# Adapter kernel on one core: warming matmuls, the place of the last down product, and the last pair's ub term

### What does this kernel compute?

```python
B, S, D, H, C = 64, 64, 256, 64, 128            # x: (B, S, D), conditions: (B, C), float32
dg = conditions @ down_gamma                     # (B, H)
db = conditions @ down_beta
ug = conditions @ up_gamma                       # (B, D)
ub = conditions @ up_beta
w_down = down_project[None] * dg[:, None, :] + db[:, None, :]
down = einsum('bsd,bdh->bsh', x, w_down)
act  = relu(down)
w_up = up_project[None] * ug[:, None, :] + ub[:, None, :]
up   = einsum('bsh,bhd->bsd', act, w_up)
out  = x + (up + x)                              # 2*x + (act @ up_project)*ug + sum_h(act)*ub
```

### What was edited?

Three things are changed, and the sizes of the groups are not. (1) Six warming matmuls run on a tile that VectorE fills with ones as its first instruction, so they don't wait for the identity matrix; the five ahead of the transpose of cond and the two ahead of the coefficient rows are gone. (2) TensorE makes the down product of group 9 right behind that of group 8, ahead of the up products of groups 7 and 8; VectorE's scaling, GpSimd's addition of halves and ScalarE's relu of group 9 move forward with it. (3) GpSimd and ScalarE no longer make the ub term of pair 15: VectorE adds sum * ub in PSUM with two instructions of 128x256, then adds 2x, and the last store waits for that.

```diff
--- before.py
+++ after.py
@@ -18,7 +18,9 @@
 NG = len(SIZES)
 FIRST = [sum(SIZES[:g]) for g in range(NG + 1)]
 MAXP = max(SIZES)
-WARM = (5, 2)
+NP = FIRST[NG]
+LAST = NP - 1
+WARM = 6
 
 
 def adapter_kernel(nc, x, cond, down_project, down_gamma, down_beta,
@@ -52,6 +54,7 @@
         ones = sbuf("ones", [P, H])
         up_sb = sbuf("up_sb", [P, D + 1])
         ident = sbuf("ident", [P, P])
+        warm_sb = sbuf("warm_sb", [P, P])
         table_warm = sbuf("table_warm", [P, 1])
         coef = sbuf("coef", [P, 2, P])
         ugb = sbuf("ugb", [P, 2, D])
@@ -75,6 +78,7 @@
         out_done = sem("out_done")
         zeroed = sem("zeroed")
         ident_ready = sem("ident_ready")
+        warm_ready = sem("warm_ready")
         ones_ready = sem("ones_ready")
         table_ready = sem("table_ready")
         condT_ps_ready = sem("condT_ps_ready")
@@ -93,6 +97,7 @@
         act_sum_ready = sem("act_sum_ready")
         ub_part_ready = sem("ub_part_ready")
         ug_part_ready = sem("ug_part_ready")
+        ub_added = sem("ub_added")
         resid_ready = sem("resid_ready")
         out_ready = sem("out_ready")
 
@@ -115,7 +120,10 @@
 
             for g in range(NG):
                 tiles = tiles_of(FIRST[g], SIZES[g])
-                sp.wait_ge(out_ready, FIRST[g + 1])
+                if g < NG - 1:
+                    sp.wait_ge(out_ready, FIRST[g + 1])
+                else:
+                    sp.wait_ge(resid_ready, NP)
                 sp.dma_start(out_rows[:, tiles, :], out_sb[:, tiles, :]).then_inc(out_done, 16)
             sp.wait_ge(out_done, 16 * NG)
 
@@ -143,10 +151,12 @@
 
             add_down(0)
             add_down(1)
-            for s in range(NG):
+            for s in range(NG - 1):
                 add_ub(FIRST[s])
-                if s + 2 < NG:
+                if s + 2 < NG - 1:
                     add_down(s + 2)
+                if s == NG - 4:
+                    add_down(NG - 1)
                 for n in range(FIRST[s] + 1, FIRST[s + 1]):
                     add_ub(n)
 
@@ -195,19 +205,24 @@
             move_xT(1)
             relu(0)
             move_xT(2)
-            for s in range(NG):
+            for s in range(NG - 2):
                 move_sum(FIRST[s])
                 if s + 3 < NG:
                     move_xT(s + 3)
                 for n in range(FIRST[s] + 1, FIRST[s + 1]):
                     move_sum(n)
-                if s + 1 < NG:
-                    relu(s + 1)
+                relu(s + 1)
+                if s == NG - 3:
+                    relu(NG - 1)
                 for n in range(FIRST[s], FIRST[s + 1]):
                     scale_ub(n)
+            move_sum(LAST - 1)
+            move_sum(LAST)
+            scale_ub(LAST - 1)
 
         @block.vector
         def _(dve):
+            nc.vector.memset(warm_sb[:, :], 1.0).then_inc(warm_ready, 1)
             nc.vector.memset(ones[:, :], 1.0).then_inc(ones_ready, 1)
             nc.vector.memset(up_sb[:, D:D + 1], 1.0).then_inc(ones_ready, 1)
 
@@ -249,29 +264,42 @@
                                                in1=up_ps[:, n % 2, :, 0:D],
                                                op0=ALU.mult, op1=ALU.add).then_inc(resid_ready, 1)
 
+            def add_ub(n):
+                dve.wait_ge(act_sum_ready, n + 1)
+                for j in range(2):
+                    nc.vector.scalar_tensor_tensor(out=up_ps[:, n % 2, j, 0:D], in0=ugb[:, 1, :],
+                                                   scalar=act_sum[:, n % 4, j:j + 1], in1=up_ps[:, n % 2, j, 0:D],
+                                                   op0=ALU.mult, op1=ALU.add).then_inc(ub_added, 1)
+                dve.wait_ge(ub_added, 2)
+
             scale_down(0)
             move_ugb()
             scale_down(1)
-            for s in range(NG):
+            for s in range(NG - 2):
                 pairs = range(FIRST[s], FIRST[s + 1])
-                early = s + 2 < NG and SIZES[s + 2] < MAXP
                 for n in pairs:
                     multiply_ug(n)
-                if early:
-                    scale_down(s + 2)
+                if s == NG - 4:
+                    scale_down(NG - 2)
                 for n in pairs:
                     add_x(n)
-                if s + 2 < NG and not early:
+                if s < NG - 4:
                     scale_down(s + 2)
+                if s == NG - 4:
+                    scale_down(NG - 1)
+            multiply_ug(LAST - 1)
+            multiply_ug(LAST)
+            add_x(LAST - 1)
+            add_ub(LAST)
+            add_x(LAST)
 
         @block.tensor
         def _(pe):
             mm = nc.tensor.matmul
+            pe.wait_ge(warm_ready, 1)
+            for _ in range(WARM):
+                mm(down_ps[:, 0, 0:P], warm_sb[:, :], warm_sb[:, :], start=True, stop=True)
             pe.wait_ge(ident_ready, 1)
-
-            def keep_warm(times):
-                for _ in range(times):
-                    mm(down_ps[:, 0, 0:P], ident[:, :], ident[:, :], start=True, stop=True)
 
             def cond_transpose():
                 pe.wait_ge(cond_in, 16)
@@ -341,10 +369,8 @@
                                   start=True, stop=True)
                     last.then_inc(up_ps_ready, 1)
 
-            keep_warm(WARM[0])
             cond_transpose()
             transpose_x(0)
-            keep_warm(WARM[1])
             coef_rows()
             down(0)
             transpose_x(1)
@@ -352,8 +378,10 @@
             for s in range(NG):
                 if s + 2 < NG:
                     transpose_x(s + 2)
-                if s + 1 < NG:
+                if s + 1 < NG - 1:
                     down(s + 1)
+                if s == NG - 3:
+                    down(NG - 1)
                 up(s)
 
 
```

### Where does the old version spend its time?

How to read it: one execution, slowest core, us unless ns; L and a number is a source line. 1 busy time by engine, 2 the same in 40 slices (tenths; PEclk the granted TensorE clock), 3 DMA queues, 4 the chain that set the end, 5 groups by cost and what they waited for, 6 DMA issues and landing times.

```text
span 46.7 us, 1063 instructions
## 1 busy us (share of the span) xinstructions
PE 35.2 (75%) x377; PEld 25.2 (54%) x377; DVE 27.8 (60%) x47; ACT 28.4 (61%) x70; POOL 26.7 (57%) x32
## 2 busy tenths in 40 slices
PE   0699999979999999999999999999639632500000
PEld 0797898268866738748748758658425420200000
DVE  1002004251755739989989989999697796565000
ACT  0390500708097486689999999689597693837000
POOL 3200000300300952943998998998998999994900
PEclk9999999999999999999999999999999999965555
DMA  0398989999999744032000820901902806419632
GB/s 0 90 273 260 278 282 338 281 295 362 411 400 409 298 179 153 4 142 83 14 0 0 362 88 7 414 35 49 400 0 102 348 0 253 190 56 404 235 125 100
DMA packets 3972, 9.00 MB, mean 193 GB/s; under 512 B 960, under 2 KB 1408, under 8 KB 3968
## 3 DMA queue, kind: packets, MB, share of 16 engines
q1 hardware_dynamic: 3584, 8.75, 51.3%
q10 hardware_dynamic: 384, 0.20, 1.8%
HBM read 4.75 MB, written 4.19 MB: 192 GB/s over the span
## 4 chain that ended last, share of the span: by engine, by line
PE 25%; POOL 18%; issue 13%; DMA 12%; ACT 12%; SPq 6%; POOLq 3%; DVE 3%; ACTq 1%
DMA x_sb<-in_x 12%; POOL out_sb L141 11%; PE down_ps L322 10%; PE up_ps L340 10%; ACT ub_part L191 8%; POOL down_sum L134 7%; PE xT_ps L305 5%; DVE up_ps L242 3%; POOLq L35 3%; SPq L114 3%; ACT act L175 2%; SPq L108 2%; SPq L111 1%; SPq L110 1%; ACTq L35 1%
## 5 line engine op out<-in xcount | busy, mean ns | idle before, releaser
L141 POOL TENSOR_TENSOR out_sb<-out_sb,ub_part 128x512 f32<-128x512 f32 x16 | 20.4, 1273 | 6.8 <-ACT ub_part L191 6.5
L191 ACT ACTIVATE ub_part<-ugb,act_sum 128x256 f32<-128x256 f32 x32 | 13.8, 495 | 0.0
L340 PE MATMUL up_ps<-up_sb,act 64*128 64x257 f32 x64 | 9.7, 411 | 4.0 <-DVE out_sb L248 2.4
L134 POOL TENSOR_TENSOR down_sum<-scaled 128x256 f32<-128x256 f32 (+1 forms) x10 | 6.2, 621 | 10.1 <-DVE scaled L228 10.1
L167 ACT ACTIVATE xT<-xT_ps 128x1024 f32<-128x1024 f32 (+1 forms) x10 | 8.5, 854 | 5.5 <-PE xT_ps L305 5.5
L248 DVE SCALAR_TENSOR_TENSOR out_sb<-x_sb,up_ps 128x512 f32<-128x512 f32 x16 | 10.7, 682 | 1.4 <-ACT act_sum L182 1.4
L242 DVE TENSOR_TENSOR up_ps<-up_ps,ugb 128x512 f32<-128x512 f32 x16 | 10.6, 696 | 1.4 <-PE up_ps L340 1.3
L340 PEld LDWEIGHTS up_ps<-up_sb,act 64*128 64x128 f32 x64 | 5.3, 185 | 7.8 <-ACT act L175 7.2
L322 PE MATMUL down_ps<-xT,dp_sb 128*64 128x256 f32 (+1 forms) x80 | 9.3, 353 | 0.0
L322 PE MATMUL down_ps<-xT,ones 128*64 128x256 f32 (+1 forms) x80 | 8.6, 336 | 0.0
L228 DVE TENSOR_TENSOR scaled<-down_ps,coef 128x512 f32<-128x512 f32 (+1 forms) x10 | 5.8, 585 | 4.4 <-PE down_ps L322 4.0
(11 more groups left out here) (16 smaller groups left out, 5.8 us busy)
## 6 DMA issues: line engine op xcount, KB each, us to landing
x_sb<-in_x SPq DMA_DIRECT2D x6, 512.0 KB, 8.0
out<-out_sb SPq DMA_DIRECT2D x6, 512.0 KB, 2.6
x_sb<-in_x SPq DMA_DIRECT2D x4, 256.0 KB, 6.9
out<-out_sb SPq DMA_DIRECT2D x4, 256.0 KB, 2.0
up_sb<-in_L_cond_up_project ACTq DMA_DIRECT2D x2, 64.0 KB, 3.4
up_cond<-in_L_cond_up_gamma SPq DMA_DIRECT2D x1, 128.0 KB, 3.5
up_cond<-in_L_cond_up_beta SPq DMA_DIRECT2D x1, 128.0 KB, 4.3
dp_sb<-in_L_cond_down_project SPq DMA_DIRECT2D x1, 64.0 KB, 2.9
```

The costliest lines, as they stand in the source:

```text
L134: nc.gpsimd.tensor_tensor(down_sum[:, g % 2, 0:cols], scaled[:, g % 2, 0:cols], scaled[:, g % 2, cols:2 * cols], ALU.add).then_inc(down_su ...
L141: nc.gpsimd.tensor_tensor(out_sb[:, tiles, :], out_sb[:, tiles, :], ub_part[:, n % 4], ALU.add).then_inc(out_ready, 1)
L191: nc.scalar.activation(ub_part[:, n % 4, j, :], ugb[:, 1, :], ACT.Copy, scale=act_sum[:, n % 4, j:j + 1]).then_inc(ub_part_ready, 1)
L340: last = mm(up_ps[:, n % 2, j, 0:D + 1], act[rows, g % 2, n - FIRST[g], :], up_sb[rows, :], start=True, stop=True)
```

### What were the times without the change?

| | us |
|---|---|
| median of 3 runs | 49.15 (48.75 to 49.82) |
| the profiled execution, its own time | 48.89 |
| span of the profiled execution | 46.7 |
| TensorE matmul busy | 35.2 (75%) |
| GpSimd busy | 26.7 (57%) |
| ScalarE busy | 28.4 (61%) |
| VectorE busy | 27.8 (60%) |

### Did it help?

The edit saved 2.9% of the run time.

| | before | changed |
|---|---|---|
| median of 4 runs, us | 49.11 (48.75 to 49.82) | 47.68 (47.45 to 48.37) |
| profiled execution, us | 48.89 | 47.71 |
| its span, us | 46.7 | 45.7 |

The ratio is 0.971, with a 95% interval of 0.964 to 0.978: faster by 1.4 us. The two profiled executions differ by 1.18 us and their spans by 1.0 us, less than the medians; so what follows accounts for about 1.0 us of span.

The account below looks back on a forecast made before the run. Head bound by the load of x, counted as zero; GpSimd sets the tail's end. 42.4 + 2.6 + up to 0.3 = 45.0 to 45.3 us for 46.7; 49.15 - 1.4 = 47.8 us, range 47.1 to 48.6 us.

Parts of the forecast that it names:

- its sum: Tail: 42.4 + 2.6 + up to 0.3 = 45.0 to 45.3 us in place of 46.7 us, 1.4 us less.
- The prediction had 42.4 and 42.1 us: Tail: GpSimd ends pair 14 at about 42.4 us, VectorE ends pair 15 near 42.1 us.
- The head counted as zero: Head: bound by the load of x until 9.64 us, so removing or advancing warming matmuls moves nothing behind it.
- The step that missed: End of tail: two 256 KB stores issued some 0.4 us apart; 2.6 us for 512 KB plus up to 0.3 us.
- The strongest way to the other side: Head: TensorE idles waiting for x, its clock falls; costs about 3 us, ending near 50.5 us; slower by over 2% 0.07.
- The weaker way: Tail: ScalarE does relu 9 ahead of the ub parts of pairs 12 and 13, leaving GpSimd waiting some 0.5 us.

### Why was the prediction right, and which of its steps missed?

The prediction said 47.8 us (47.1 to 48.6), from the tail alone; measured were 47.68 us against 49.11 us before, ratio 0.971. The direction and the size were right, but its sum left out the time between the landing of the last store and the end of the span, and it didn't foresee the fall of the clock in the tail.

- **Main cause: GpSimd no longer makes the last addition, and VectorE has its input early enough to make it instead.** Before, GpSimd ended at 44.25 us, behind 0.59 us of waiting for ScalarE and 1.26 us for pair 15. Now it ends with pair 14 at 42.43 us, and VectorE ends pair 15 at 42.12 us. The prediction had 42.4 and 42.1 us. The second of these is in part luck: it came with up products slowed by a lower clock, which the prediction didn't expect, and in an execution without that fall VectorE ended 0.67 us earlier, counted from group 7's up products.
- **Both parts are needed, shown by undoing each.** Counted from the start of the up products of group 7 (pairs 12 and 13), the last engine ended at 9.60 us before and 7.90 us after the change. With the early down product but GpSimd's addition kept it ended at 8.97 us; with VectorE's addition but the old order of products, at 8.93 us. Alone they save 0.63 and 0.67 us, together 1.70 us. The first alone removes GpSimd's wait and leaves its 1.26 us; the second alone leaves VectorE waiting for the relu of group 9, which GpSimd's halves release only behind the ub term of pair 12. The times of the two, 0.972 and 0.984 of the kernel before, have intervals of about 0.01 either way, so the order of size comes from the traces.
- **The head counted as zero: held within the span, in every trace but one.** The transposes of group 2 wait for x (9.64 us before, 9.53 us after), and the up products of group 7 start 25.0 us behind that landing, with the old warming and with the new. Starting the coefficient rows earlier moved nothing behind it. The time with the old warming put back, 0.975 (0.958 to 0.992), agrees, but is too wide to prove it.
- **The step that missed is the time behind the engines' end.** The prediction put 2.6 us there, the landing time of 512 KB, and up to 0.3 us on top. Its last store did land about 2.9 us behind GpSimd's end: it was issued 0.41 us behind, because SyncE first issues the store of pair 14 (each takes 0.33 to 0.45 us of SyncE), and landed 2.5 us later. But the span ends 0.4 us after that landing. The kernel before has the same 0.4 us: its last store was issued at 44.28 us and landed 2.0 us later, at 46.3 us, while the prediction read the end of the span, 46.7 us, as the landing. So the term was 3.27 us and not 2.6 to 2.9.
- **What the engines gained and what went back.** The engines end 1.82 us earlier, and the time behind them grew from 2.45 to 3.27 us, so 0.82 us went back: 0.38 us by the later issue of the last store and the rest by its slower landing, as two stores of 256 KB share the DMA engines (373 GB/s from 43.35 to 44.70 us). The 512 KB store ahead of them is not the cause here, as its bytes had ended when theirs began (90 GB/s from 43.10 to 43.35 us). With the store of pair 14 left out, the span ended 10.16 us behind the start of group 7's up products, and with it 10.89, 11.17 (the changed kernel) and 11.68 us behind in three executions. But without it the last store waits for VectorE alone, and VectorE ended 0.68 us earlier there than in the changed kernel, as the clock stayed up. So the second store costs time, but how much isn't fixed: between 0.3 and 1.5 us.
- **Between the last bytes and the landing** the changed kernel spends some 0.6 us: the bytes stream until 44.7 us, and the last store lands at 45.3 us. The Trainium skill, "DMA: Bandwidth & Descriptors", section "Anatomy of one DMA — SWDGE (gpsimd) path", says of its path that completion is reported only when the last byte is confirmed in its target memory. These stores are issued by SyncE, not on that path, but the trace agrees with it. The same section puts one transfer on its path at about 2.0 us plus its bytes over 436 GB/s. By that a lone 256 KB store would be 2.6 us, an estimate; the one of SyncE in the trace before took 2.0 us, and the measurement decides.
- **Not foreseen: TensorE's clock fell in the tail.** With the last down product moved forward, TensorE idles 1.56 us ahead of the last two pairs. The clock then fell to the lower level (1.2 GHz), and their up products took 1.98 us; in an execution with the same idle time in which the clock stayed up they took 1.30 us. ScalarE makes the ub part of pair 14 only behind the sum of pair 15, so GpSimd waited 0.21 us. With the clock up GpSimd ended 0.24 us earlier relative to group 7. Keeping TensorE busy with nine extra matmuls kept the clock at 1.0 but ran 2.27 us, longer than the gap, and gave GpSimd back only 0.09 us.
- **Why the total still fitted.** The forecast span was 45.0 to 45.3 us and the measured one 45.7 us, 1.0 us less than before instead of 1.4 (the sum took the smaller end of its own 1.4 to 1.7). The medians moved by 1.43 us. Of the difference, 0.22 us is that the profiled execution of before (48.89 us) lay below its median (49.11 us), and 0.03 us that the one of after lay above its own: scatter of single executions. Another 0.18 us lies outside the spans (2.19 us before, 2.01 us after), and that is no scatter: in 22 further executions of the kernel before, whose spans are on record to 0.1 us, the time exceeds the span by 2.17 to 2.26 us, and in 35 of the changed kernel and its variants by 1.75 to 2.17 us, 2.04 us on average. With the new warming alone it is 2.02 to 2.10 us, with the old warming in the changed kernel 2.04 to 2.15 us; its cause stays open. No term of the sum held it. So the hit is better than the sum deserved, and in part luck.
- **The strongest way to the other side** was that TensorE's clock falls while it waits for x, at a price of about 3 us. It wasn't seen in the changed kernel. In one execution of the kernel before with the new warming alone it was: TensorE idled 2.04 us, the mean clock was 0.55 from 11 to 13 us, and group 7's up products came 1.37 us late, so the price was half of the estimate in that one. The Trainium skill, "TensorE: Matmul & The Clock Gate", section "What's actually happening", says that idleness takes the clock to 1.2 GHz; this trace agrees, with the 0.55 behind its idle time. But idleness of about that length didn't always do it: in the changed kernel with the products in their old order TensorE waited 2.53 us for x, until 11.05 us, and the clock stayed at 1.0. That the new warming makes such a fall more frequent is not shown: on one chip 2 of 8 executions with it alone had a mean clock of 0.90 or less, and 6 of 11 of the kernel before, which took 51.65 to 52.39 us there against 48.5 us at best. No trace of those was kept, so how much of their time is the clock stays open.
- **The weaker way**, that relu 9 ahead of the ub parts of pairs 12 and 13 makes GpSimd wait 0.5 us, didn't come: GpSimd runs from 37.14 to 40.96 us without a gap.

### What carries over to other kernels?

When the engine that ends last hands its final item to another, work out when the other has its inputs: here either step alone saved about 0.65 us of engine time and both together 1.7 us. Then price the end by the last store: when the queue can issue it, when it lands beside the other stores in flight, and what the kernel before spends between its last landing and the end of its span, which stays. Here these were 0.41, 2.5 and 0.4 us, against 0.03, 2.0 and 0.4 us before, and nearly half of what the engines saved went back. An idle stretch made by moving a matmul forward can lower TensorE's clock for the work behind it, so look for the slack of that work too.

### What did the runs show of the hardware?

- The same idle gap of TensorE, 1.56 us at the same place, ended in up products of 1.98 us, 1.82 us and (with the clock still up, twice) 1.30 us in four executions. Whether a gap of this length lowers the clock differed by execution.
- From the landing of group 2's x to the up products of group 7, some 25 us and many hand-overs between five engines repeat within 0.02 us in seven traces of eight, while the landing itself moved from 9.53 to 11.05 us; in the eighth the clock fell behind the landing, and they took 26.38 us. In these traces, then, the load of x scatters the start of the tail by up to 1.5 us, and TensorE's clock behind it added 1.37 us once.
- A 256 KB store took 2.0 us from issue to landing alone, 2.5 us when issued 0.37 us behind another of 256 KB, and 2.8 us when issued 0.5 us behind one of 512 KB. From the landing of the last store to the end of the span it was 0.4 us in every trace.
